# Embedding gathers by position, and the first encoder layer in two halves of the batch

**Trace summary.** How to read it: one execution, slowest core, us unless ns; L and a number is a source line. 1 busy time by engine, 2 the same in 40 slices (tenths; PEclk the granted TensorE clock), 3 DMA queues, 4 the chain that set the end, 5 groups by cost and what they waited for, 6 DMA issues and landing times. The chain is left out here.

```text
span 1753.6 us, 29344 instructions
## 1 busy us (share of the span) xinstructions
PE 1464.1 (83%) x9713; PEld 762.1 (43%) x9713; DVE 975.0 (56%) x2925; ACT 822.1 (47%) x1347; POOL 318.9 (18%) x322
## 2 busy tenths in 40 slices
PE   3435443879997979996899887999899899999998
PEld 1211111853334934442465554666466533333332
DVE  3231111148885178885677764999455555555554
ACT  1132222137673147775788873666433333333332
POOL 7777750000000000002000003333255100000000
PEclk9655555989998989997899996999899879999999
DMA  4899998210000200002000000111000000000000
GB/s 69 44 56 64 54 47 29 67 51 1 1 2 15 85 5 2 1 1 76 1 2 2 2 2 21 49 48 48 28 0 0 0 7 19 19 25 19 19 19 31
DMA packets 61345, 45.21 MB, mean 26 GB/s; under 512 B 10042, under 2 KB 54211, under 8 KB 61112
## 3 DMA queue, kind: packets, MB, share of 16 engines
q1 hardware_dynamic: 54840, 37.25, 15.1%
q0 software_dynamic: 6400, 6.57, 5.9%
HBM read 21.96 MB, written 6.81 MB: 16 GB/s over the span
## 5 line engine op out<-in xcount | busy, mean ns | idle before, releaser
L493 POOL DMA_INDIRECT e_rows<-in_item_emb_dram,e_ids x200 | 188.9, 944 | 63.2 <-issue 60.0
L812 ACT ACTIVATE f_g<-f_pf,gelu_b 128x400 f32<-128x400 f32 x256 | 139.1, 601 | 17.2 <-PE f_pf L756 15.2
L1657 DVE TENSOR_SCALAR x_hm<-x_pf,x_b 128x512 f32<-128x512 f32 x100 | 75.1, 751 | 120.5 <-PE x_pf L1560 120.5
L674 PE MATMUL c_po<-region,toep 100*100 (+3 forms) x1024 | 120.5, 279 | 24.9 <-PEq L449 14.1
L1616 ACT ACTIVATE x_hm<-x_pf,x_b 128x512 f32<-128x512 f32 x100 | 68.7, 687 | 132.8 <-PE x_pf L1560 132.8
L674 PEld LDWEIGHTS c_po<-region,toep 100*100 100x100 f32 (+1 forms) x1024 | 116.9, 175 | 28.5 <-issue 28.3
L756 PE MATMUL f_pf<-f_z,d1c 64*64 64x400 f32 x1024 | 117.7, 532 | 0.0
L1560 PE MATMUL x_pf<-x_xn,x_w1c 64*128 64x512 f32 x400 | 114.8, 651 | 0.0
L858 DVE BATCH_NORM_STATS2 f_stats<-conv_out 100x6 f32<-100x64 f32 x512 | 108.6, 220 | 0.0
L1567 PE MATMUL x_po<-x_hm,x_w 128*64 128x512 f32 x400 | 107.6, 620 | 0.0
L970 POOL TENSOR_TENSOR a_wbase<-a_wbase,ident 128x128 f32<-128x128 f32 x2 | 1.2, 622 | 570.7 <-DMA a_wbase<-in_r_base_dram 570.7
(11 more groups left out here) (257 smaller groups left out, 3119.0 us busy)
## 6 DMA issues: line engine op xcount, KB each, us to landing
toep<-lag_kernels SPq DMA_DIRECT2D x32, 314.1 KB
region<-e_x SPq DMA_DIRECT2D x100, 64.0 KB
out_dram<-x_outs SPq DMA_DIRECT2D x25, 256.0 KB, 2.0
r_wa<-expert_w SPq DMA_DIRECT2D x64, 64.5 KB, 1.8
r_wb<-expert_w SPq DMA_DIRECT2D x64, 64.5 KB, 1.8
e_rows<-in_item_emb_dram,e_ids POOLq DMA_INDIRECT x200
expert_w<-in_r_w_dram SPq DMA_DIRECT2D x1, 2193.0 KB, 8.1
e_dft<-in_dft_dram SPq DMA_DIRECT2D x1, 315.6 KB
```

What stands on the lines that cost most here:

```text
L493: pool.indirect_dma_start(rows[:, t % SLOTS, q * HID:(q + 1) * HID], None, D["item_emb"], bass.IndirectOffsetOnAxis(ap=ids[:, token:token ...
L674: mm = pe.matmul(po[k][bank][0:NJ, (2 * po_par + ch) * NB:(2 * po_par + ch + 1) * NB], toep[0:rows, k, 2 * bank + ch, a:a + SEQ - 1:2], G. ...
L812: act.activation(g[:, n % 2, 2 * ck + par, :], pf[2 * ck + par][:, 0:COLS], ACT.Gelu, bias=G.gelu_b[:, layer, ck:ck + 1]).then_inc(gelu_do ...
L1657: dve.tensor_scalar(hm[:, 1, ck, :], pf[1][:, :], b1[:, ck:ck + 1], 0.0, ALU.add, ALU.max).then_inc(relu1, 1)
```

**Old kernel.**

- median of 3 runs: 1756.18 us (1745.62 to 1758.33)
- the profiled execution: 1755.39 us
- its span: 1753.6 us
- PE busy: 1464.1 us, 83%
- DVE busy: 975.0 us, 56%
- ACT busy: 822.1 us, 47%
- POOL busy: 318.9 us, 18%
- one of the 512 statistics instructions (100x64) of the two feed-forwards: 220 ns
- first matmul of convolution 0: 310.65 us
- mean granted TensorE clock: 0.888

**Reference program.**

```python
x = item_emb[input_ids] + pos_emb[None, :, :]        # 128 x 200 x 64
x = _ln(x, ln0_w, ln0_b)
for l in range(2):
    f = jnp.fft.rfft(x, axis=1, norm='ortho')
    w = (cw[l, :, :, 0] + 1j * cw[l, :, :, 1])[None]
    y = jnp.fft.irfft(f * w, n=seq_len, axis=1, norm='ortho')
    x = _ln(y + x, fln_w[l], fln_b[l])
    h = gelu(einsum('bsh,hf->bsf', x, d1_w[l]) + d1_b[l])
    h = einsum('bsf,fh->bsh', h, d2_w[l]) + d2_b[l]
    x = _ln(h + x, iln_w[l], iln_b[l])
```

**Patch.** The indices are laid out by position: one gather now fetches, for one sequence and the even or the odd positions, 100 rows straight onto the 100 partitions of position pairs. That makes 256 gathers of 100 rows, in 16 groups ("pairs" of feed-forward tiles, 8 sequences, 16 gathers). `Rows.normalise` does the statistics of a group on VectorE, `Rows.apply` writes the normalised rows on ScalarE right into the region. The embedding phase issues 136 gathers and normalises the first 8 groups (64 sequences). Convolution 0 and feed-forward 0 share one block and go in two halves: convolution of 64 sequences, feed-forward steps on them, then convolution of the other 64, and the other feed-forward steps. The other 120 gathers and 8 normalisations are placed among the steps of the first half. The scale and bias of the first normalisation are folded into the Toeplitz matrices, with an extra row of `rise` for both layers. Both halves load all Toeplitz matrices, so layer 0 loads 32 instead of 16; three slots hold them instead of two, in layer 1 too, whose convolution loop is now unrolled.

```diff
+SEQ_IDS = 2 * NB
+EIGHT = 2 * SEQ_TILE
+GATHERS = 2 * EIGHT
+HALF_PAIRS = NB // EIGHT // 2
+TOEP_SLOTS = 3
+CONV_STEPS = HID // CH
+SECOND_HALF = SEQ_TILES // 2 - 1
+ROW_SLOTS = 3
+TINY = 1e-12 * HID
...
+class Rows:
+    def __init__(self, ctx, nc, G):
+        sb = lambda n, s, d=F32: ctx.enter_context(nc.sbuf_tensor("t_" + n, s, d))
+        sem = lambda n: G.ctx.enter_context(nc.semaphore("t_" + n))
+        self.ids, self.pos = sb("ids", [NJ, SEQ_IDS], I32), sb("pos", [NJ, PC])
+        self.rows = sb("rows", [NJ, ROW_SLOTS, EIGHT * PC])
+        self.stats = sb("stats", [NJ, GATHERS, 6])
+        self.diff, self.mean2, self.spread, self.total, self.trial = (
+            sb(n, [NJ, GATHERS]) for n in ("diff", "mean2", "spread", "total", "trial"))
+        self.guess, self.shift = sb("guess", [NJ, 2, GATHERS]), sb("shift", [NJ, 2, GATHERS])
...
+    def gather(self, pool, G, first, last):
+        for i in range(first, last):
+            pair, q = i // GATHERS, i % GATHERS
+            if q == 0:
+                at_least(pool, self.applied, GATHERS * (pair - ROW_SLOTS + 1))
+            pool.indirect_dma_start(self.rows[:, pair % ROW_SLOTS, q * HID:(q + 1) * HID], None, G.dram["item_emb"],
+                                    bass.IndirectOffsetOnAxis(ap=self.ids[:, i:i + 1], axis=0)
+                                    ).then_inc(self.rows_here[pair % ROW_SLOTS], 16)
+    def normalise(self, dve, pair):
+        slot, k = pair % ROW_SLOTS, pair % 2
+        tokens = self.rows[:, slot, :].rearrange("p (b f) -> p b f", f=PC)
+        st, guess = self.stats, self.guess[:, k, :]
+        def follow(ins):
+            self.links += 1
+            ins.then_inc(self.chain, 1)
+            dve.wait_ge(self.chain, self.links)
+        dve.wait_ge(self.pos_here, 16)
+        dve.wait_ge(self.rows_here[slot], 16 * GATHERS * (pair // ROW_SLOTS + 1))
+        dve.tensor_tensor(tokens, tokens, self.pos[:].unsqueeze(1).to_broadcast([NJ, EIGHT, PC]),
+                          ALU.add).then_inc(self.summed, 1)
+        dve.wait_ge(self.summed, pair + 1)
+        for g in range(GATHERS):
+            dve.bn_stats(st[:, g, :], self.rows[:, slot, g * HID:(g + 1) * HID]).then_inc(self.counted, 1)
+        dve.wait_ge(self.counted, GATHERS * (pair + 1))
+        at_least(dve, self.applied, GATHERS * (pair - 1))
+        dve.tensor_tensor(self.mean2[:], st[:, :, 1], st[:, :, 4], ALU.add)
+        dve.tensor_tensor(self.spread[:], st[:, :, 2], st[:, :, 5], ALU.add)
+        follow(dve.tensor_tensor(self.diff[:], st[:, :, 1], st[:, :, 4], ALU.subtract))
+        follow(dve.scalar_tensor_tensor(out=self.total[:], in0=self.diff[:], scalar=HID / 4.0, in1=self.diff[:],
+                                        op0=ALU.mult, op1=ALU.mult))
+        follow(dve.scalar_tensor_tensor(out=self.total[:], in0=self.total[:], scalar=TINY, in1=self.spread[:],
+                                        op0=ALU.add, op1=ALU.add))
+        follow(dve.tensor_scalar(guess.bitcast(I32), self.total[:].bitcast(I32), -0.5, HALF_BITS, ALU.mult, ALU.add))
+        for turn in range(3):
+            follow(dve.scalar_tensor_tensor(out=self.trial[:], in0=guess, scalar=-0.5, in1=guess, op0=ALU.mult,
+                                            op1=ALU.mult))
+            follow(dve.tensor_tensor(self.trial[:], self.trial[:], self.total[:], ALU.mult))
+            follow(dve.scalar_tensor_tensor(out=guess, in0=self.trial[:], scalar=1.5, in1=guess, op0=ALU.add,
+                                            op1=ALU.mult))
+        dve.scalar_tensor_tensor(out=self.shift[:, k, :], in0=self.mean2[:], scalar=-0.5, in1=guess, op0=ALU.mult,
+                                 op1=ALU.mult).then_inc(self.normal_ready, 1)
+    def apply(self, act, G, pair):
+        slot, k = pair % ROW_SLOTS, pair % 2
+        act.wait_ge(self.normal_ready, pair + 1)
+        for g in range(GATHERS):
+            b, par = pair * EIGHT + g // 2, g % 2
+            act.activation(G.bp[0:NJ, par * HID:(par + 1) * HID, b], self.rows[:, slot, g * HID:(g + 1) * HID],
+                           ACT.Identity, bias=self.shift[:, k, g:g + 1],
+                           scale=self.guess[:, k, g:g + 1]).then_inc(self.applied, 1)
...
+                pool.wait_ge(R.ids_here, 16)
+                R.gather(pool, G, 0, HALF_PAIRS * GATHERS + GATHERS // 2)
...
+                act.wait_ge(cleared, 1)
+                for pair in range(HALF_PAIRS):
+                    R.apply(act, G, pair)
+                    if pair == 2:
                         ssm_on_scalar(act)
-                        act.preload_act_table_set("natural_log_exp_and_others")
...
+                work = {0: (lags,), 1: (folds,), 2: ssm_on_vector[0:2], 3: ssm_on_vector[2:4]}
+                for pair in range(HALF_PAIRS):
+                    R.normalise(dve, pair)
+                    for part in work.get(pair, ()):
+                        part()
+def load_toeplitz(sp, G, layer, load):
+    t, slot = load % CONV_STEPS, load % TOEP_SLOTS
     src = bass.AP(G.lag_dram.tensor, G.lag_dram[layer].offset + t * (CH * NLAG), [[2, NJ], [NLAG, CH], [1, SEQ + 1]])
-    sp.dma_start(G.toep[0:NJ, t % 2, :, :], src).then_inc(G.toep_here[layer][t % 2], 16)
-    if layer:
-        sp.dma_start(G.toep[NJ:NJ + 1, t % 2, :, :], G.rise_dram[t * CH:(t + 1) * CH, :].unsqueeze(0)
-                     ).then_inc(G.toep_here[layer][t % 2], 16)
+    sp.dma_start(G.toep[0:NJ, slot, :, :], src).then_inc(G.toep_here[layer][slot], 16)
+    sp.dma_start(G.toep[NJ:NJ + 1, slot, :, :], G.rise_dram[t * CH:(t + 1) * CH, layer, :].unsqueeze(0)
+                 ).then_inc(G.toep_here[layer][slot], 16)
+class Conv:
+    def __init__(self, nc, G, layer, sem, banks, sequences):
+        self.layer, self.sequences, self.banks = layer, sequences, banks
+        self.toep_here = G.toep_here[layer]
+        self.made, self.vector_out, self.scalar_out = sem("conv_made"), sem("vector_out"), sem("scalar_out")
+        self.steps = HID // CH
+    def tensor_step(self, pe, G, t, part):
+        n, b = self.sequences, part * self.sequences
+        load = part * self.steps + t
+        slot = load % TOEP_SLOTS
+        pe.wait_ge(self.toep_here[slot], 32 * (load // TOEP_SLOTS + 1))
+        done = part * self.steps + t - 4
+        if done >= 0:
+            pe.wait_ge((self.vector_out, self.scalar_out)[t % 2], done // 2 + 1)
+        for ch in range(CH):
+            for po_par in range(2):
+                for in_par in range(2):
+                    a = 1 - po_par + in_par
+                    rows = NJ + 1 - in_par
+                    mm = pe.matmul(self.banks[t % 4][0:NJ, (po_par * CH + ch) * n:(po_par * CH + ch + 1) * n],
+                                   G.toep[0:rows, slot, ch, a:a + SEQ - 1:2],
+                                   G.bp[0:rows, in_par * HID + CH * t + ch, b:b + n],
+                                   start=(in_par == 0), stop=(in_par == 1))
+        mm.then_inc(self.made, 1)
+    def views(self, G, t, part):
+        n, b = self.sequences, part * self.sequences
+        out = G.y[:, b:b + n, :].rearrange("p b (o c) -> p o b c", o=2)[:, :, :, CH * t:CH * (t + 1)]
+        return out, self.banks[t % 4][0:NJ, :].rearrange("p (o c b) -> p o b c", o=2, c=CH)
+    def vector_step(self, dve, G, t, part):
+        dve.wait_ge(self.made, part * self.steps + t + 1)
+        out, bank = self.views(G, t, part)
+        dve.tensor_copy(out, bank).then_inc(self.vector_out, 1)
+    def scalar_step(self, act, G, t, part):
+        act.wait_ge(self.made, part * self.steps + t + 1)
+        out, bank = self.views(G, t, part)
+        act.activation(out, bank, ACT.Identity).then_inc(self.scalar_out, 1)
...
-                run_steps(pe, steps, 0, step)
+                run_unrolled(pe, steps, 0, step)
...
-        grouped = lambda a: a.rearrange("p (g c) -> p g c", c=HID)
+        front = not last
+        R, C = G.rows, Conv(nc, G, layer, sem, pf, NB // 2) if front else None
 
         with nc.Block() as block:
-            if not last:
+            if front:
                 @block.sync
                 def _(sp):
-                    for early in range(2):
+                    for load in range(TOEP_SLOTS, 2 * CONV_STEPS):
+                        sp.wait_ge(C.made, load + 1 - TOEP_SLOTS)
+                        load_toeplitz(sp, G, layer, load)
+                    sp.wait_ge(C.made, 2 * CONV_STEPS)
+                    for early in range(TOEP_SLOTS):
                         load_toeplitz(sp, G, 1, early)
+
+                @block.gpsimd
+                def _(pool):
+                    R.gather(pool, G, HALF_PAIRS * GATHERS + GATHERS // 2, 2 * HALF_PAIRS * GATHERS)
 
             @block.tensor
             def _(pe):
                 def up(n, ck):
                     at_least(pe, gelu_done, 4 * n - 2 + 2 * ck)
+                    if front and ck == 0 and n in (0, SECOND_HALF - 1):
+                        part = 1 if n == 0 else 2
```

(163 more changed lines are left out.)

68 lines of the change are left out of this document (15 added, 53 removed).

**Predicted.** Until 310.6 us the kernel was taken to only fetch and normalise embeddings, with single-row stores stretching the gathers. 184 + 56 + 134 + 56 + about 100 gave 530 against 548; predicted 1731 us, range 1697 to 1762.

**After the run.** Run time went up by 2.1%.

| | before | changed |
|---|---|---|
| median | 1754.39 us (4 runs, 1745.62 to 1758.33) | 1789.25 us (4 runs, 1788.18 to 1790.35) |
| span of the profiled run | 1753.6 us | 1787.3 us |
| PE busy | 1464.1 us | 1458.9 us |
| DVE busy | 975.0 us | 1037.4 us |
| PEld busy | 762.1 us | 834.4 us |

The ratio is 1.0206, 95% interval 1.0166 to 1.0246: about 35 us slower, where 1731 us and a gain had been forecast.

The account below looks back on a forecast made before the run.

Parts of the forecast that it names:

- start of the first half convolution: End of the embedding phase: 128 gathers, about 162 us, plus 8 more, a normalisation, applies and barrier; near 184, 127 us earlier.
- first half convolution: Layer 0, first 64 sequences: 512 matmuls at half the columns, weight loads not shrinking, 50 to 60 us, taken as 56.
- first half's feed-forward, the other rows beside it: Feed-forward 0, VectorE's: 16 steps (78 us) plus about seven normalisations of 8 us, 134 with applies; gathers hide behind it.
- second half convolution: Layer 0, other 64 sequences: the weight loads are paid a second time, 56 us.
- the other tiles and their drain: End of feed-forward 0: the remaining 17 tiles with their drain, about 100 us.
- end: End of the first feed-forward, the sum of the five stretches: 530, against 548 before.
- The rival by which gathers and VectorE slow each other: Feed-forward 0: second half's rows 40 us late, kernel about 1775 us; strongest way to slower, no chance of its own.
- The gathers were allowed 1.24 us each: Embedding phase: GpSimd starts a gather every 1.24 us (0.944 busy, about 0.3 issue).
- the 5 us counted on for that: Embedding phase: gathers of 100 rows instead of 128 may be cheaper, each 0.1 us bringing the start 13 us nearer; 5 counted.
- The group's normalisation: Before the first half convolution: 16 statistics of 220 ns, a 1024-wide add, some 14 small dependent operations; about 8 us.
- The end of the old feed-forward: Kernel before: convolution and feed-forward of the first layer together end near 548 us.
- a gain of 4 where 2 had been allowed: Second layer's convolution: three slots instead of two may give 2 us.

**Why the prediction was wrong.**

The forecast was 1731 us (range 1697 to 1762) against a measured 1789.25. It was a sum of five stretches up to the end of the first feed-forward. Start and end of each can be read in the trace of the changed kernel:

| stretch | forecast | measured |
|---|---|---|
| start of the first half convolution | 184 us | 189.9 us |
| first half convolution | 56 | 85.6 |
| first half's feed-forward, the other rows beside it | 134 | 125.0 |
| second half convolution | 56 | 85.6 |
| the other tiles and their drain | 100 | 110.7 |
| end | 530 | 596.8 |

**The main cause of the loss is TensorE's clock in the half convolutions.** The term that failed was the half convolution. It had been sized at 56 us, from the 116 ns that a matmul of 128 columns took before, on the reasoning that the weight loads set the pace and don't shrink with the columns. That figure had been read in a stretch where the granted clock was 1.00, and nothing was said of the clock of the new stretch. With 64 columns the granted clock stayed at 0.50 for the whole of both halves though TensorE never waited, a matmul took 166 ns, and each half 85.6 us: 59 us more than forecast in all, of a miss of 58. With the same weight loads and the columns doubled in seven of eight output places, so that more work was done, the clock rose to 1.00, a half took 57.5 us and the kernel 1732.7 us, 1.0% faster than before (ratio 0.9901, 0.9877 to 0.9926). In the kernel before, one whole convolution cut into matmuls of 64 columns was granted 0.50 and took 166 ns for each as well, and the kernel became 113 us longer (one run). So both the size of the term and its cause are shown.

The pace itself was misread too, the other way. Where a few matmuls of 64 columns ran at the full clock, between others of 128, they were 84 ns apart, against 110 for those of 128 columns. By that, an estimate, a half convolution at the full clock takes 43 us and not 56 (512 of them), and the measured 85.6 us is twice that. So the 116 ns were not the loads' alone. But something that doesn't shrink with the columns does hold narrow matmuls up at either level (84 and 167 ns, where half of the 128-column spacing would be 55 and 107). That it is the weight load, whose size stayed, is likely; no run changed the load by itself. That the doubled columns took 57.5 us, close to the forecast 56, is chance: it is the price of nearly twice the columns.

The Trainium skill, page "TensorE: Matmul & The Clock Gate", section "Part 1: The HAM clock gate", says that the throttled state is the default and that "activity releases the throttle". The matmuls of 128 columns agree: 0.50 at their start, 1.00 after 4 to 6 us. Those of 64 columns don't, if activity is read as the busy time of the profile: TensorE was 100% busy in it and the throttle was not released. Its section "HAM oscillation" looks for the cause of a low clock in idle gaps of TensorE; these runs show a low clock with none.

**The overlap itself worked, and as forecast.** The gathers left over and their normalisations ran beside the first half's feed-forward in 125.0 us, below the 134 allowed. From 300 to 390 us VectorE was 84% busy (75.90 of 90 us) and TensorE 75%. In the last 11 us TensorE did next to nothing, since ScalarE was applying the last 32 gathers' rows alone. The rival by which gathers and VectorE slow each other did not come true: a gather kept GpSimd busy for 1.02 us on average in the embedding phase and for 1.04 beside the feed-forward (59.34 us for 57), and the 24.8 us for which they stood still were waits for a free slot.

**The start was nearly right, for reasons that partly cancel.** The gathers were allowed 1.24 us each, and somewhat less for having 100 rows instead of 128; they took 1.31 us (1.01 busy, 0.30 issue), so fewer rows made them no cheaper, and the 5 us counted on for that did not come. The group's normalisation was put at 8 us and took 6.6, the applies 5.5. The start came 6 us late.

**The end of the old feed-forward was misread.** It was put near 548 us; the last tile was written back at 555.4. The last stretch of the new one, the other tiles and their drain, was undersized by 11 us. Since the forecast was of the difference, 7 of these 11 us cancel. Convolution 1 took 59 us instead of 63 with three slots and the unrolled loop, a gain of 4 where 2 had been allowed; no run separates slots and loop.

**What the new gathers cost without any halves** is 39 us: with all 256 gathers ahead of one convolution of 128 columns the kernel took 1790.42 us against 1751.05 for the kernel before (7 runs beside the experiments). With 256 gathers at 1.31 us in place of 200 at 1.24 the last one ends at 342.3 us instead of 252.6, 90 us later; but the convolution starts only 45.6 us later, at 356.2 us instead of 310.65. The other 44 us come out of what stands between the last gather and the convolution: 58 us before, 14 now. The single-row stores, for which ScalarE had waited 60 us between 50 and 250 us, are gone from there; that they are the whole of it no run shows. Against this kernel without halves the halves gain 57.7 us where the clock rises, as the run with doubled columns shows (1732.7 us), and at the low clock 56.6 us are lost again. That is why halving changed nothing (1789.25 against 1790.42).

What stays open: which property of the narrow stretch holds the clock down, the columns of a matmul or the share of time that goes to weight loads. One extra matmul of 512 columns for every 16 narrow ones, ahead of each step, did not raise it (1842.65 us, one run).

**What to carry to other kernels.**

When a change halves the moving side of a matmul and keeps its weight loads, do not price the new matmul at the old one's time: that time holds at the clock at which it was read, and the narrow stretch may be granted only half of that clock, as here, however busy it looks. Look at the granted clock of the stretch that a figure comes from, and ask whether the new stretch will earn the same. Where it doesn't, wider matmuls, even with columns that are thrown away, can be the faster ones: here they gave back 56.6 us.

**What the runs showed of the hardware that was not expected.**

- A TensorE that is 100% busy in the profile with 64-column fp32 matmuls, one weight load for each, stays at a granted clock of 0.50 for 140 us on end (842 matmuls). With 128 columns and the same loads it is at 1.00 after 4 to 6 us.
- At the lower level a narrow matmul lasts 374 ns and a weight load of 100 columns 284; at the full clock 236 to 257 and 171. From start to start narrow ones are 167 and 84 ns apart, those of 128 columns 213 and 110. In one run the recorded clock was 1.00 where both durations were those of the lower level. Durations are the check on that column.
- An indirect gather of 100 rows kept GpSimd busy for 1.01 us, one of 128 rows for 0.944.
- Statistics of 100x64 lasted 0.21 us each by their rows, but 16 that followed each other took 2.12 us, 132 ns apiece: rows that overlap must not be added up.
